# Quantised self-attention: the spread of the queries waits for the sums of two batches back instead of their scores

## The edit

The spread of batch n (from the third batch on) waits until the sums over e of batch n-2 are there, instead of until the scores of batch n-2 are done. The sums come from e, which comes from the scores, so the later event implies the earlier one. No instruction of work is added, removed or altered.

```diff
@@ -737,7 +737,7 @@
             def _(pool):
                 def step(n, p, live):
                     if live(2):
-                        pool.wait_ge(s_done, n - 1)
+                        pool.wait_ge(summed, n - 1)
 
                     pool.tensor_tensor(qb[p][:, :].rearrange("p (h q) -> p h q", h=H),
                                        (m.qi if quantised else m.q)[:, tokens(n)].rearrange("p (o q) -> p o q", o=1)
```

## What the kernel has to compute

```python
def _fq(x, delta, zp, n_bits):
    xi = _round_ste(x / delta) + zp
    xq = jnp.clip(xi, 0.0, 2.0 ** n_bits - 1.0)
    return (xq - zp) * delta

def _attn(x, ctx, wq, wk, wv, wo, bo, dq, dk, dv, dw):
    ...
    sim = jnp.einsum('bhid,bhjd->bhij', _fq(q, dq, 128.0, 8), _fq(k, dk, 128.0, 8)) * SCALE
    attn = jax.nn.softmax(sim, axis=-1)
    out = jnp.einsum('bhij,bhjd->bhid', _fq(attn, dw, 0.0, 8), _fq(v, dv, 128.0, 8))
    out = out.transpose(0, 2, 1, 3).reshape(b, n, D)
    return out @ wo + bo
...
x = _attn(h1, h1, a1_wq, a1_wk, a1_wv, a1_wo, a1_bo, d_q1, d_k1, d_v1, d_w1) + x
```

## Baseline

| | us |
|---|---|
| median of 3 runs (2307.79 to 2310.9) | 2308.91 |
| the profiled execution, its time | 2313.39 |
| its span | 2311.7 |
| first and last spread of the stage start at | 1443.1 and 1588.9 |
| window 1500 to 1540 in the stage: VectorE busy | 37.18 |
| the same: TensorE, GpSimd, ScalarE busy | 18.11, 13.48, 8.87 |

### Profiler output for the unedited kernel

One profiled execution on the slowest core, in us unless ns is written; L12 is line 12 of the kernel. 1 busy time (PEld: TensorE's weight loads), 2 busy tenths in 40 slices (PEclk: granted clock), 3 DMA queues, 4 the chain that ended last, 5 costly groups with the idle time before them and its releaser, 6 DMA issues. The chain is left out here.

```text
span 2311.7 us, 58368 instructions
## 1 busy us (share of the span) xinstructions
PE 1911.3 (83%) x20005; PEld 1291.4 (56%) x20005; DVE 1630.2 (71%) x2948; ACT 1309.5 (57%) x2351; POOL 1001.5 (43%) x1181
## 2 busy tenths in 40 slices
PE   4888666699999999999887777445699999999988
PEld 3887233266666666666533444223366666666653
DVE  4899597666666666666433224998499999999984
ACT  2555243366666676666533333222588888888863
POOL 2333162355455455445000000331488888888840
PEclk9999798799999999999888888555799999999999
DMA  7777000233333233333009991000111111111100
GB/s 195 247 242 234 9 1 0 64 84 94 86 86 98 82 88 98 85 94 88 21 11 282 266 256 37 0 0 0 54 42 40 40 40 40 46 47 40 40 1 16
DMA packets 64287, 190.37 MB, mean 82 GB/s; under 512 B 19886, under 2 KB 27295, under 8 KB 64223
## 3 DMA queue, kind: packets, MB, share of 16 engines
q1 hardware_dynamic: 59614, 164.95, 26.0%
q0 software_dynamic: 4608, 24.58, 2.7%
HBM read 127.13 MB, written 25.49 MB: 66 GB/s over the span
## 5 line engine op out<-in xcount | busy, mean ns | idle before, releaser
L1284 DVE TENSOR_REDUCE c_part<-c_mxp 128x1 f32<-128x500 f32 x672 | 428.8, 678 | 211.9 <-PE c_mxp L1164 211.7
L1232 ACT ACTIVATE c_e<-c_stp 125x896 f32<-125x896 f32 x384 | 349.3, 917 | 167.7 <-PE c_stp L1178 166.4
L1927 ACT ACTIVATE c_e<-c_sp,alpha 128x750 f32<-128x750 f32 x448 | 391.8, 886 | 78.3 <-PE c_sp L1872 78.0
L1164 PE MATMUL c_mxp<-c_kh,c_qb 128*128 128x500 f16 x672 | 254.5, 381 | 7.2 <-DVE c_part L1284 3.7
L1963 DVE TENSOR_SCALAR c_ph<-c_e,c_inv 128x1500 f16<-128x1500 f32 x224 | 259.8, 1160 | 0.1
L1949 DVE TENSOR_SCALAR c_pt<-c_tp 125x768 bf16<-125x768 f16 x448 | 243.2, 546 | 1.0 <-PE c_tp L1885 0.2
L1885 PE MATMUL c_tp<-ident_h,c_ph 128*128 128x128 f16 x2688 | 223.8, 219 | 21.9 <-DVE c_pt L1949 21.5
L1885 PEld LDWEIGHTS c_tp<-ident_h,c_ph 128*128 128x128 f16 x2688 | 177.2, 98 | 106.2 <-DVE c_pt L1949 57.7
L1872 PE MATMUL c_sp<-c_ki,c_qb 128*128 128x375 bf16 x896 | 218.7, 326 | 12.2 <-ACT c_e L1927 11.8
L1178 PE MATMUL c_stp<-c_qs,c_ks 103*128 103x224 f16 x1536 | 210.2, 259 | 2.5 <-ACT c_e L1232 2.5
L742 POOL TENSOR_TENSOR s_qb<-qi,mask_head_ 128x896 bf16<-128x896 f32 (+1 forms) x32 | 54.7, 1712 | 324.8 <-SPq L735 231.9
(11 more groups left out here) (276 smaller groups left out, 3723.3 us busy)
## 6 DMA issues: line engine op xcount, KB each, us to landing
c_ct<-ctx_turned SPq DMA_DIRECT2D x64, 750.0 KB
ctx_turned<-l_ct POOLq DMA_DIRECT2D x32, 750.0 KB, 4.1
c_ks<-c_kh SPq DMA_DIRECT2D x256, 93.8 KB
f_ct<-ctx_turned SPq DMA_DIRECT2D x32, 750.0 KB
l_cn<-in_ctx SPq DMA_DIRECT2D x32, 672.0 KB
f_cn<-in_ctx SPq DMA_DIRECT2D x32, 672.0 KB
c_ks<-c_kl SPq DMA_DIRECT2D x128, 93.8 KB
l_cn<-in_ctx SPq DMA_DIRECT2D x32, 78.0 KB
```

What stands on the lines that cost most here:

```text
L1164: pe.matmul(mxp[:, (PIECES * p + s) % 2, 0:500], qh[p][:, 128 * (s // 3):128 * (s // 3) + 128], kh[p][:, 500 * (s % 3):500 * (s % 3) + 500 ...
L1232: act.activation(e[:, j % (2 * GROUP), :].rearrange("p (a c) -> p a c", a=2), stp[0:KP, 2 * (j % 2):2 * (j % 2) + 2, 0:448], ACT.Exp, scal ...
L1284: dve.reduce_max(part[:, s // 3, s % 3:s % 3 + 1], mxp[:, (PIECES * p + s) % 2, 0:500], axis=AX.X).then_inc(piece_max, 1)
L1927: act.activation(e[t % E_BUFFERS][:, HALF * h:HALF * h + HALF] .rearrange("p (k c) -> p k c", k=2), sp_[:, 2 * h:2 * h + 2, 0:375], ACT.Ex ...
```

## Measured

The kernel needs nearly the same time, 0.49% less.

The changed kernel takes 2298.66 us (median of 6 runs) against 2309.23 us of the kernel before (6 runs), a ratio of 0.9951 with a 95% interval of 0.9938 to 0.9964: 10.6 us faster (8 to 14 us by the interval), where 8 were forecast.

What follows compares the result with a forecast made beforehand. VectorE was taken to set the stage's pace, partly held by GpSimd's spread; 1.4 us gained less 1.0 and 0.1 gives 0.3 us a batch, 28 times, 8 us: 2301 us predicted, range 2295 to 2309.

Steps and rivals of the forecast that it cites:

- The multiplication would be let go: VectorE's multiplication by the inverse sums (L890), held about 1.4 us a batch by GpSimd's spread, would become free: 1.4 us gained.
- The scaling would be caught in its place: VectorE's small scaling of the sums (L878) would lie beside the spread and end 1.0 us later, shifting all behind it.
- The copy out of PSUM would not be caught: VectorE's copy (L845), ahead of the scaling, stays unheld; if caught, each batch loses 0.2 us, to 2315 us; slower given 0.10.
- The spread has slack before its scores: GpSimd's spread, started 0.15 to 0.2 us behind the sum's end (L863), has over a microsecond before its scores.
- VectorE sets the pace: In the changed stage VectorE bounds the batch: busy 37.2 us of a window of 40, 5.06 us a batch.
- The sum: Net over a batch of the stage: 1.4 - 1.0, less 0.1, is 0.3 us, 28 times, 8 us.

## Review

### Why the prediction was right

The main cause of the 10.6 us (2309.23 to 2298.66 us, ratio 0.9951, 0.9938 to 0.9964) is that GpSimd's spread of 1.69 us now meets another operation of VectorE. In this stage a spread does not run side by side with the multiplication of the exponentials by the inverse sums, nor with VectorE's scaling, clipping or rounding from SBUF to SBUF. Such an operation, if the spread has gone first, ends only at or shortly after the spread's end (the scaling 0.02 us after it, the multiplication 0.43). Before, the spread met the multiplication, 1918 ns on average instead of 556. After, it meets the scaling of seven sums a row, 1300 ns instead of 213. The batch takes 4.79 us instead of 5.06, and the stage 155.7 us instead of 164.2.

- **The multiplication would be let go, 1.4 us.** Right: it now lasts 556 ns, 1.36 us less. That it is free where it begins together with a spread had been read from one batch at the start of the stage (0.57 us), and this part is less safe: with the scaling moved ahead in the kernel before, it began 0.02 us after the spread and lasted 2.08 us. The forecast did not hang on it, since with the change the multiplication starts 0.9 us after the spread's end.
- **The scaling would be caught in its place, 1.0 us, and 0.1 us more on average for the batches in which the copy follows the sum without a gap.** Right: it lasts 1.21 and, in those batches, 1.40 us instead of 0.21, 1.09 us more on average. That a scaling of 7 elements can be held had been read from the first batch of the kernel before, where four spreads follow each other and it lasted 1.50 us. Moved directly behind the sum, so that it starts 0.15 us ahead of the spread, it lasts 0.23 us, and the kernel takes 2271.57 us (ratio 0.9855, 0.9825 to 0.9886, to 2304.16 us of the kernel before in the same series), 3.74 us a batch: the scaling was what kept back the rest of the gain.
- **The copy out of PSUM would not be caught.** Right: it lasts 617 ns in both kernels, and now most of it lies beside a spread. This was the step that decided the sign: with the copy held as well, the kernel would have come out slower than before, by the estimate made then. It had been read from a like copy in the last stage, which never took over 560 ns; there, in the kernel before, one of 0.55 us from 1903.15 lies beside a GpSimd operation that lasts from 1902.50 to 1903.70. The Trainium skill, "SBUF — State Buffer", section "Who interferes with whom", has the same division: VectorE's copies and `tensor_scalar` in their two-port modes contend with GpSimd, operations with two inputs in SBUF contend with a GpSimd instruction that reads SBUF, a `tensor_reduce` never does on trn2, and one of the two fully blocks. The traces agree: `tensor_scalar` from SBUF to SBUF was held at 1.30, 1.70 and 1.73 us (scaling, clipping, rounding, against 0.21, 0.21 and 0.36 free), the multiplication with two inputs in SBUF at 1.92, while the sums stayed at 0.53 to 0.56 and the mask, with one of its two inputs in PSUM, at 0.37 to 0.39. The inverse of the seven sums, also from SBUF to SBUF, stayed at 0.18 to 0.20 us beside a spread. For the copy, the Trainium skill, "VectorE: DVE Perf Modes", section "Why PSUM operands drop a tier", says that an operand in PSUM rules the two-port modes out; the 617 ns beside a spread, the same as without one, agree.
- **The spread has slack before its scores.** Right: TensorE waits for spreads 4.6 us in all, twice, before and after alike, and with the change the spread starts 0.19 us behind the sum, as estimated. The spread that ends at 1522.35 is first read by scores at about 1526.06.
- **VectorE sets the pace.** Too simple for the kernel before. Its 93% of busy time held 1.36 us of standing still in each batch of 5.06, and the pace was a loop: the multiplication ends 0.43 us after the spread, the rounding follows, TensorE turns the tiles and does output, values and scores, and the end of the scores starts the next spread. A move of the scaling to right behind the sum in the kernel before let VectorE come to the multiplication earlier, and there it was held the longer, up to 2.08 us: the kernel took 2303.51 us, ratio 0.999 (0.997 to 1.001) to the 2304.16 us of the kernel before in that series. The forecast didn't suffer from it, since it compared two timelines of VectorE and not two loads.
- **The sum: 0.3 us a batch, in the 28 batches whose spread waits, is 8 us.** Right: 0.28 us a batch, and the stage gave 8.5 us. The other 2 us of the medians' difference are not explained by a run; they lie within what the stretch ahead of the stage varies by from one profile to another: it ended between 1430.4 and 1443.1 us in six kernels that are the same up to there.

Two further runs close off other readings. With the spread behind the multiplication of two batches back, a third place, the clipping of the values is held for 1.70 us, and the kernel takes 2303.63 us (ratio 0.9996, 0.9982 to 1.0011, to the same 2304.16 us): a later spread isn't a better one. With the spread cut to one head of 16 (the other heads left out), nothing is held, a batch takes 3.70 us and the kernel 2264.15 us (ratio 0.983, 0.9798 to 0.9861). The hold by the spread cost the changed kernel's stage 30.0 us of its 155.7 still; with the scaling ahead of the spread, 28.7 us of them come back with all 16 heads spread.

### What to carry to other kernels

Where GpSimd works beside a busy VectorE, don't ask when its result is needed but which of VectorE's operations its instruction will lie on: in this stage sums, the inverse and operations that read PSUM passed beside it. Move a short scaling or clipping from SBUF to SBUF out of that stretch, since seven elements a row caught for 1.1 us cost as much as a large tile caught for 1.1 us. Compare the shortest and the median duration of the same line; one that is long only beside another engine's work is held, and its busy time is waiting. The first batches of a pipelined stage, where the engines meet in another order than later, are a free experiment in the trace one already has.

### What the runs showed of the hardware

- The hold does not scale with the work of the operation held: 128x7 took up to 1.75 us (in the first batch of the changed kernel) and 56x128 took 1.71 (with the spread behind the multiplication), against 0.21 us free for both. What counts is how much of the spread is left.
- It works both ways. In an early batch of the kernel before, a spread and a multiplication began together at 1452.64. The multiplication lasted its free 0.57 us, the spread 2.11 us instead of 1.69, and the rounding behind the multiplication was then held for 1.73 us instead of 0.36:

```profile
1452.64 2.11 POOL L742 TENSOR_TENSOR s_qb<-qi,mask_head_ 128x896 bf16<-128x896 f32 x1 [2.95 <-PE s_sp L757]
...
1453.24 1.73 DVE L892 TENSOR_SCALAR s_pr<-s_pn 128x392 bf16<-128x392 f32 x1
```

- Which of the two goes on can be read from their starts where these lie apart: with 0.15 us of lead the scaling and the rounding passed in their free time, and with 0.15 us of lead the spread held the multiplication (1.97 us) in the kernel before. Within some hundredths of a microsecond the starts do not tell. A multiplication that began 0.02 us after the spread was free in one early batch of the kernel before (0.55 us, from 1457.56) and held for 2.08 us with the scaling moved ahead there; the first scaling of the changed kernel began 0.04 us ahead of its spread and was held for 1.75.
- How little decides this: with the scaling moved directly behind the sum, VectorE starts it 0.03 us after the sum's end, and GpSimd, which waits for the same sum, starts the spread after 0.18. That the scaling came first by 0.15 us was worth 28.7 us of a stage of 155.7.
